# Two of the four evictions of a feed-forward's inner layer moved from ScalarE to VectorE, in the first stage of a three-stage transformer kernel

## The chip, the cores and the metric

The kernel runs on one core of one Trainium2 chip. The metric is the device time of one execution in microseconds; less is better. The core has TensorE (PE) for matrix products, VectorE (DVE), ScalarE (ACT), GpSimd (POOL) and SyncE (SP), each with its own queue of instructions that are carried out in order; semaphores tie the queues together.

## The reference

There are 64 sequences of 64 rows of 128 numbers, 4096 rows in all, in float32. Four blocks follow each other, each added to its input. The first is the one that the change touches: a post-norm transformer layer with self-attention, cross-attention to `ctx` and a feed-forward of inner width 512.

```python
def _L0_xattn_ref(tgt, memory, ...):
    q, k, v = tgt @ in_proj_w.T + in_proj_b            # three products
    sa = softmax(q @ k.T / sqrt(128)) @ v @ out_proj_w.T + out_proj_b
    x = _ln(tgt + sa, g1, be1)
    ca = softmax((x @ wq.T + bq) @ (memory @ wk.T + bk).T / sqrt(128)) @ (memory @ wv.T + bv)
    x = _ln(x + ca, g2, be2)
    ff = relu(x @ w1.T + b1) @ w2.T + b2               # w1 is 512 x 128, w2 is 128 x 512
    return _ln(x + ff, g3, be3)

x = x + _L0_xattn_ref(_layernorm(x), ctx, ...)
x = x + _L0_ffn_ref(_layernorm(x), ...)                # 16 heads, then 8 experts, two per row
x = x + _L1_xattn_ref(_layernorm(x), ctx, ctx, ...)
x = x + _L1_ffn_ref(_layernorm(x), ...)
```

## The kernel before

The 4096 rows are cut into 8 groups of 512 (`NG = 8`), each of four tiles of 128 rows (`GT = 4`). Three stages follow each other: the first block, the second block with its routing and experts, and the last two blocks. The change lies in the first stage alone.

**The pipeline of the first stage.** It runs in 11 passes (`PASSES = NG + 3`), written out by hand for every engine in a function `a_pass(p)`. In pass p four groups are in work: group a = p goes through self-attention, b = p - 1 through cross-attention, c = p - 2 through the feed-forward, d = p - 3 through the last norm. So a pass in which all four are there is one from 3 to 7, and the feed-forward is at work in passes 2 to 9. The order within each engine's `a_pass` is the order of its queue; nothing is scheduled automatically.

**The feed-forward.** TensorE's `up(c, f)` for f = 0 to 3 computes one block of the inner layer, 128 units by 512 rows, into bank 7, 6, 7, 6 (`banks[:, 7 - f % 2, :]`). Each block is taken from its bank into `a_h[:, f, :]` with the bias column `f1` added and negative values cut to zero; in the listing this eviction is `hidden`. When all four are taken, `down(c, 0, 1)` and later `down(c, 2, 3)` compute the outer layer, in bank 7 again. Between them in TensorE's queue stand the second attention's product with the values (`attend(2, b)`), the next group's transposes (`rows_T`) and those of its context (`context_T`, which writes bank 6).

**ScalarE's queue in a pass, before.** q and k of group a, the second norm's rows (`apply(2, c)`), the transposed rows of the first norm, v, transposed rows of the second norm, the second queries, blocks 0 and 1 of the inner layer, the exponentials of the first attention, k2, block 2, the exponentials of the second attention, the next group's first norm (`apply_first`, line 643), v2, block 3, the third norm's rows, the next group's transposed rows and context, the first norm's rows (`apply(1, a)`). All evictions go through `take` (line 678).

**VectorE's queue in a pass, before.** The sum and statistics of the third norm, the shifts of both attentions (`a_shift`: maximum, line 986, and difference, line 990), the statistics of the input two groups ahead (`first_stats`), the attended rows of the first attention (`a_attended`: reciprocal, line 1000, and rows, line 1002) with the statistics of the first norm (`a_stats`, lines 927 to 939), then the same of the second attention, and last two sums for the output.

**GpSimd** computes each norm's reciprocal root (`pool_rstd`, a power in line 413 and a product in line 415) and sums with row vectors (line 474). A norm therefore runs from VectorE to GpSimd to ScalarE, and its transposes to TensorE.

`A["h"]` counts blocks taken from the banks by ScalarE; `A["up"]` counts blocks that TensorE has finished.

Of the kernel before, what the change touches and what calls it, by code (L numbers as in the profile page):

```python
# [17 lines left out]
ALU = mybir.AluOpType  # L18
# [48 lines left out]
def build(nc, io, out):  # L67
    with ExitStack() as ctx:
# [201 lines left out]


        W = sems("w", "turned fused a_in b_in c_in const mask0 masks vec_share shared bias sum sum_all chain ternary bit_T bit_copied")
        A = sems("a", "x_first x_moved ctx0 ctx1 x_T ctx_T src kv q k v qk_out v_out k2 k2_out v2 v2_out s sub p_T p_out pv y y3 n1_T res1 n2_T res2 q1 q1_out up h dn wide out out0 out1")
        L0, LA, L1, L2 = (sems(p, "st rs ap") for p in ("l0", "la", "l1", "l2"))
        HEADS = "q k q_out km v vs s sub p_T ex pv at a_T a_out o"
        H = sems("h", HEADS)
# [397 lines left out]
        def _(act):  # L674
# [28 lines left out]
            def a_pass(p):  # L703
                a, b, c, d = p, p - 1, p - 2, p - 3
                if a < NG:
                    take(a_q[:, :], banks[:, 0, :], "q", a + 1, "qk_out", bias=col("a_q"))
                    take(a_k[:, :], banks[:, 2, :], "k", a + 1, "qk_out", bias=col("a_k"))
                if 0 <= c < NG:
                    apply(2, c, lambda t: a_y2[:, t, :], a_xh2)
                if c == NG - 1:  # L710
                    keep_kv(1, 2)
                if 0 <= b < NG:
                    take(a_res1[:, :], banks[:, 1, :], "n1_T", b + 1, "res1", bias=col("be1"), scale=col("g1"))
                if a < NG:
                    take(a_v[:, :, 0:D], bank_tiles(0), "v", a + 1, "v_out", func=ACT.Copy)
                if 0 <= c < NG:
                    take(a_res2[:, :], banks[:, 6, :], "n2_T", c + 1, "res2", bias=col("be2"), scale=col("g2"))
                if 0 <= b < NG:
                    take(a_q1[:, :], banks[:, 1, :], "q1", b + 1, "q1_out", bias=col("c_q"))
                if 0 <= c < NG:  # L720
                    hidden(c, 0, 1)
                if a < NG:
                    exp(1, a)
                    take(a_k2[:, a % 2, :], banks[:, 1, :], "k2", a + 1, "k2_out", bias=col("c_k"))
                if c == NG - 1:
                    keep_kv(3)
                if 0 <= c < NG:
                    hidden(c, 2)
                if 0 <= b < NG:
                    exp(2, b)  # L730
                if b == NG - 1:
                    keep_kv(0)
                if a + 1 < NG:
                    apply_first(a + 1)
                if a < NG:
                    take(a_v2[:, a % 2, :, 0:D], bank_tiles(0), "v2", a + 1, "v2_out", func=ACT.Copy)
                if 0 <= c < NG:
                    hidden(c, 3)
                if 0 <= d < NG:
                    apply(3, d, lambda t: a_y3[:, t, :], a_xh3)  # L740
                if a + 1 < NG:
                    source(a + 1)
                if a < NG:
                    apply(1, a, lambda t: a_y1[:, t, :], a_xh1)
# [217 lines left out]
        def _(dve):  # L962
# [29 lines left out]
            def a_stats(place, n, y):  # L992
                dve_stats(dve, LA, nth(STATS_3_1_2, place, n), lambda t: y[:, t, :], stats_a[:, place - 1, :, :], a_small(place))

            def a_attended(k, n, rows, y):

                at = nth(BOTH, k, n)
                dve.wait_ge(A["pv"], at + 1)
                over = rc_a[:, k - 1, :]
                step(dve.reciprocal(over.rearrange("p (b u) -> p b u", b=2), banks[:, 4:6, 0:2 * (D + 1)].rearrange("p b (u c) -> p b u c", c=D + 1)[:, :, :, D:D + 1].rearrange("p b u a -> p b (u a)")))  # L1000
                for t in range(GT):
                    dve.scalar_tensor_tensor(out=y[:, t, :], in0=attended_rows(t), scalar=over[:, t:t + 1], in1=rows[:, t, :], op0=ALU.mult, op1=ALU.add).then_inc(A["y"], 1)
                dve.wait_ge(A["y"], (at + 1) * GT)

            def a_pass(p):
# [7 lines left out]
                    a_shift(1, a)  # L1013
                if 0 <= b < NG:
                    a_shift(2, b)
                if a + 2 < NG:
                    first_stats(a + 2)
                if a < NG:
                    dve.wait_ge(A["wide"], nth(WIDE, "bias", a) + 1)
                    a_attended(1, a, a_xb, a_y1)  # L1020
                    a_stats(1, a, a_y1)
# [443 lines left out]
        def _(pe):  # L1465
# [37 lines left out]

            def up(c, f):
                if f >= 2:
                    pe.wait_ge(A["h"], c * FB + f - 1)
                mm(pe, banks[:, 7 - f % 2, :], weight("f1", f), a_res2[:, :]).then_inc(A["up"], 1)

            def down(c, *tiles):
                pe.wait_ge(A["h"], (c + 1) * FB)  # L1510
                for t in tiles:
                    for f in range(FB):
                        last = mm(pe, bank_tiles(7)[:, t, :], a_h[:, f, t * P:(t + 1) * P], w_t[:, BLOCKS.index(("f2", f)), :], start=f == 0, stop=f == FB - 1)
# [16 lines left out]
            def a_pass(p):  # L1530
# [64 lines left out]
                if nxt:  # L1595
                    rows_T(a + 1)
                    if c >= 0:
                        pe.wait_ge(A["h"], (c + 1) * FB)
                    context_T(a + 1)
                if 0 <= c < NG:  # L1600
                    down(c, 2, 3)
# [342 lines left out]
```

## Time and profile before

| | |
|---|---|
| runs before, us | 948.64, 936.73, 946.9 (median 946.9) |
| the profiled execution, us | 944.13 |
| its span from first to last instruction, us | 942.4 |
| TensorE, busy in the span | 719.6 us, 76% |
| VectorE | 595.5 us, 63% |
| ScalarE | 534.4 us, 57% |
| GpSimd | 407.8 us, 43% |
| mean granted clock of TensorE, share of full speed | 0.865 |
| last sum of the first stage written | 226.75 us + 0.69 us |

The span lacks what lies around the instructions, 1.7 us in this execution. Busy shares are means over three stages that have different limits; the first stage is about a quarter of the span.

### The profile page before, as it was taken

The page shows a single profiled execution, that of the slowest core. Times are in us where ns is not written, and L with a number is a line of the kernel's source. Part 1 is how long each engine was busy: PE and PEld are TensorE (multiplying, and loading weights), DVE is VectorE, ACT ScalarE, POOL GpSimd, SP SyncE. Part 2 cuts the span into 40 slices and gives each one's busy share as a digit, 9 for nine tenths or more (in the row PEclk, how much of TensorE's full clock was granted, in tenths as well). Part 3 has the DMA queues.
Part 4 walks back from the last instruction along what each step waited for, and adds up shares of the span by engine and source line. Part 5 has one row for each costly group of instructions (what it writes and reads, how often), then busy time and mean ns, then how long its engine had stood idle before and what let it go on. Part 6 is the DMA issues. An engine that isn't in the chain of part 4 may idle for free.

```text
span 942.4 us, 15361 instructions
## 1 busy us (share of the span) xinstructions
PE 719.6 (76%) x5279; PEld 537.3 (57%) x5287; DVE 595.5 (63%) x1787; ACT 534.4 (57%) x1047; POOL 407.8 (43%) x493
## 2 busy tenths in 40 slices
PE   4688888776699898989823898548878878878733
PEld 3466666544377686676723888515646546546522
DVE  4657776523268888777742443434787788786964
ACT  3677777544546565556412555423486687686653
POOL 4355665421212654444457777487743431120110
PEclk9999999879589988788855999856999799889965
DMA  9200000002200100011112444511101000000000
GB/s 303 65 12 23 23 12 12 12 12 62 51 1 13 35 25 25 23 35 35 36 37 57 107 112 104 152 49 44 32 12 29 23 13 12 1 12 13 1 11 23
DMA packets 37276, 39.08 MB, mean 41 GB/s; under 512 B 5392, under 2 KB 30032, under 8 KB 36944
## 3 DMA queue, kind: packets, MB, share of 16 engines
q1 hardware_dynamic: 30800, 24.70, 9.3%
q0 software_dynamic: 6400, 13.40, 5.4%
q8 instruction: 44, 0.72, 0.3%
q14 instruction: 32, 0.26, 0.1%
HBM read 22.71 MB, written 15.37 MB: 40 GB/s over the span
## 4 chain that ended last, share of the span: by engine, by line
PE 43%; DVE 20%; ACT 17%; POOL 9%; issue 7%; DMA 4%; another core or an unknown queue 0%; DVEq 0%; SPq 0%; ACTq 0%; POOLq 0%
PE banks L1392 36%; PE banks L1388 4%; PE banks L1438 3%; POOL arena L583 3%; DVE mx L945 3%; ACT arena L655 2%; ACT arena L643 2%; POOL arena L612 2%; ACT arena L687 2%; ACT arena L667 2%; ACT arena L678 2%; DMA arena<-xs_scratch,row_i 2%; DVE arena L958 1%; DVE am L1276 1%; DVE arena L947 1%
## 5 line engine op out<-in xcount | busy, mean ns | idle before, releaser
L1392 PE MATMUL banks<-arena 128*128 128x128 f32 (+2 forms) x2592 | 294.0, 352 | 21.7 <-DVE arena L958 12.0
L1392 PEld LDWEIGHTS banks<-arena 128*128 128x128 f32 (+1 forms) x2592 | 234.4, 180 | 78.6 <-issue 37.3
L1388 PE MATMUL banks<-ident,arena 128*128 128x128 f32 x320 | 57.6, 309 | 63.1 <-ACT arena L643 33.6
L667 ACT ACTIVATE arena<-banks 128x512 f32<-128x512 f32 x128 | 67.7, 597 | 60.6 <-PE banks L1438 60.5
L1388 PEld LDWEIGHTS banks<-ident,arena 128*128 128x128 f32 x320 | 41.1, 158 | 86.9 <-issue 52.4
L945 DVE TENSOR_REDUCE mx<-banks 128x16 f32<-128x1024 f32 x64 | 78.0, 1218 | 19.8 <-PE banks L1392 19.2
L1392 PE MATMUL banks<-arena,w_t 128*128 128x512 f32 x160 | 87.4, 650 | 3.2 <-ACT arena L678 1.5
L1438 PE MATMUL banks<-ident,arena 128*128 128x128 f32 x512 | 73.7, 297 | 15.3 <-DVE arena L947 15.0
L1392 PE MATMUL banks<-w_t,arena 128*128 128x128 f32 x448 | 66.6, 304 | 17.5 <-ACT arena L678 9.5
L947 DVE TENSOR_TENSOR arena<-banks,mx 128x1024 f32<-128x1024 f32 x64 | 78.3, 1224 | 2.2
L583 POOL DMA_INDIRECT arena<-xs_scratch,row_i x72 | 68.0, 944 | 23.8 <-issue 19.5
L1392 PEld LDWEIGHTS banks<-w_t,arena 128*128 128x128 f32 x448 | 61.0, 215 | 28.8 <-ACT arena L678 16.2
L544 POOL DMA_INDIRECT xs_scratch<-arena,slot_i x64 | 62.3, 974 | 30.9 <-issue 20.4
L1438 PEld LDWEIGHTS banks<-ident,arena 128*128 128x128 f32 x512 | 62.8, 154 | 21.8 <-DVE arena L947 21.8
L612 POOL DMA_INDIRECT arena<-y_scratch,yp_i x64 | 60.9, 952 | 29.6 <-issue 17.8
L678 ACT ACTIVATE arena<-banks,cols 128x512 f32<-128x512 f32 x80 | 55.8, 701 | 31.2 <-PE banks L1392 29.3
L413 POOL TENSOR_TENSOR small_a<-small_a,minus_half 128x4 f32<-128x4 f32 x24 | 26.5, 1104 | 87.1 <-DVE small_a L939 87.1
L413 POOL TENSOR_TENSOR rstd<-var_e,minus_half 128x4 f32<-128x4 f32 x16 | 17.1, 1069 | 95.4 <-DVE var_e L939 95.3
L474 POOL TENSOR_TENSOR arena<-arena,row_vec 128x512 f32<-128x512 f32 x40 | 50.5, 1270 | 4.5 <-ACT arena L687 1.8
L413 POOL TENSOR_TENSOR small<-small,minus_half 128x4 f32<-128x4 f32 x24 | 24.5, 1021 | 60.8 <-DVE small L939 60.8
L687 ACT ACTIVATE arena<-arena,small_a 128x128 f32<-128x128 f32 x96 | 39.4, 485 | 14.6 <-POOL small_a L415 14.4
L588 POOL TENSOR_TENSOR arena<-x_all,row_vec 128x512 f32<-128x512 f32 x8 | 10.1, 1264 | 83.3 <-DVE arena L1307 83.2
(245 smaller groups left out, 1316.3 us busy)
## 6 DMA issues: line engine op xcount, KB each, us to landing
y_scratch<-arena SPq DMA_DIRECT2D x36, 128.0 KB
ctx_now<-in_ctx SPq DMA_DIRECT2D x8, 256.0 KB, 3.2
x_scratch<-arena SPq DMA_DIRECT2D x8, 256.0 KB, 2.4
x_scratch<-arena SPq DMA_DIRECT2D x16, 128.0 KB, 2.3
out<-arena SPq DMA_DIRECT2D x8, 256.0 KB, 2.3
x_all<-x_scratch SPq DMA_DIRECT2D x2, 896.0 KB, 8.9
arena<-xs_scratch,row_i POOLq DMA_INDIRECT x72
row_vec<-in_rows SPq DMA_DIRECT2D x1, 1024.0 KB, 8.3
```

The costliest lines, as they stand in the source:

```text
L413: gp.tensor_tensor(out=at[4], in0=at[3], in1=minus_half[:, :], op=ALU.pow).then_inc(L["rs"], 1)
L544: gp.indirect_dma_start(out=xs_dram, out_offset=bass.IndirectOffsetOnAxis(ap=slot_i[:, k, t:t + 1], axis=0), in_=xg[:, k, t, :].bitcast(I3 ...
L583: gp.indirect_dma_start(out=gx[:, n % GBUF, t, :].bitcast(I32), out_offset=None, in_=xs_dram, in_offset=bass.IndirectOffsetOnAxis(ap=row_i ...
L612: gp.indirect_dma_start(out=yg[:, f % 2, k, t, :], out_offset=None, in_=y_dram, in_offset=bass.IndirectOffsetOnAxis(ap=yp_i[:, tile:tile + ...
L667: act.activation(pr_T[:, k % 2, g, :, :, :], banks[:, 2 * (k % 2) + g, :].rearrange("p (r u k) -> p r u k", r=2, u=2), ACT.Exp).then_inc(H ...
L678: act.activation(out, b, func, **how).then_inc(A[sem], 1)
L687: act.activation(out[:, t, :], tile(t), ACT.Identity, bias=at[-1][:, t:t + 1], scale=at[4][:, t:t + 1]).then_inc(LA["ap"], 1)
L945: dve.reduce_max(of_unit(mx, k), unit_scores(k), X).then_inc(H["sub"], 1)
L947: dve.tensor_tensor(out=unit_probs(k), in0=unit_scores(k), in1=of_unit(mx, k).unsqueeze(2).to_broadcast([P, 16, SEQ]), op=ALU.subtract).th ...
L1388: last = pe.transpose(bank_tiles(bank)[:, t, :], tiles[:, t, :], ident[:, :])
L1392: return pe.matmul(dst, lhsT, rhs, start=start, stop=stop, skip_group_check=True)
L1438: last = pe.transpose(bank_tiles(2 * c + g)[:, 2 * pair + u, :], pr[:, c, g, pair, 2 * u:2 * u + 2, :].rearrange("p j k -> p (j k)"), iden ...
```

## The change

Blocks 2 and 3 of the inner layer are taken from their banks by VectorE instead of ScalarE. Two calls leave ScalarE's `a_pass`, two enter VectorE's: block 2 between the second attention's shift and `first_stats`, block 3 between `first_stats` and the first attention's attended rows. A new semaphore `A["h_low"]` counts VectorE's blocks, and `A["h"]` now counts two blocks a pass instead of four. `down` waits for both semaphores, `context_T` for the new one alone, and `up(c, 2)` and `up(c, 3)` still for blocks 0 and 1.

```diff
 (ScalarE, a_pass)
-                if 0 <= c < NG:
-                    hidden(c, 2)
                 if 0 <= b < NG:
                     exp(2, b)
...
-                if 0 <= c < NG:
-                    hidden(c, 3)
                 if 0 <= d < NG:
                     apply(3, d, lambda t: a_y3[:, t, :], a_xh3)
 (VectorE)
+            def hidden(c, f):
+                dve.wait_ge(A["up"], c * FB + f + 1)
+                dve.tensor_scalar(out=a_h[:, f, :], in0=banks[:, 7 - f % 2, :], scalar1=col("f1", f), scalar2=0.0, op0=ALU.add, op1=ALU.max).then_inc(A["h_low"], 1)
+
...
                 if 0 <= b < NG:
                     a_shift(2, b)
+                if 0 <= c < NG:
+                    hidden(c, 2)
                 if a + 2 < NG:
                     first_stats(a + 2)
+                if 0 <= c < NG:
+                    hidden(c, 3)
                 if a < NG:
                     dve.wait_ge(A["wide"], nth(WIDE, "bias", a) + 1)
 (TensorE)
             def up(c, f):
                 if f >= 2:
-                    pe.wait_ge(A["h"], c * FB + f - 1)
+                    pe.wait_ge(A["h"], c * 2 + f - 1)
...
             def down(c, *tiles):
-                pe.wait_ge(A["h"], (c + 1) * FB)
+                pe.wait_ge(A["h"], (c + 1) * 2)
+                pe.wait_ge(A["h_low"], (c + 1) * 2)
...
                     if c >= 0:
-                        pe.wait_ge(A["h"], (c + 1) * FB)
+                        pe.wait_ge(A["h_low"], (c + 1) * 2)
                     context_T(a + 1)
```

VectorE's queue before, from the second attention's shift of a full pass to the first attended rows (line 990 is the shift's difference, 927 to 939 the statistics of `first_stats`, 1000 and 1002 the attended rows):

```order
L990 TENSOR_TENSOR arena<-banks,top 64x4x64 [waits a_sub]
L990 TENSOR_TENSOR arena<-banks,top 64x4x64
L927 BN_STATS stats<-x_all 128x6 x4
L930 TENSOR_TENSOR small<-stats 128x4 [waits l0_st]
...
L939 TENSOR_SCALAR small<-small 128x4 [waits l0_st]
L1000 RECIPROCAL rc_a<-banks 128x4 [waits a_pv,a_wide]
L1002 SCALAR_TENSOR_TENSOR arena<-banks,rc_a,arena 128x128 [waits w_chain]
```

The statistics follow the shift at once, and the attended rows follow the statistics. The same place after the change, where the lines stand four lower ahead of the new function and four higher behind it:

```order
L986 TENSOR_TENSOR arena<-banks,top 64x4x64 [waits a_sub]
L986 TENSOR_TENSOR arena<-banks,top 64x4x64
L993 TENSOR_SCALAR arena<-banks,cols 128x512 [waits a_up]
L923 BN_STATS stats<-x_all 128x6 x4
L926 TENSOR_TENSOR small<-stats 128x4 [waits l0_st]
...
L935 TENSOR_SCALAR small<-small 128x4 [waits l0_st]
L993 TENSOR_SCALAR arena<-banks,cols 128x512 [waits a_up]
L1000 RECIPROCAL rc_a<-banks 128x4 [waits a_pv,a_wide]
L1002 SCALAR_TENSOR_TENSOR arena<-banks,rc_a,arena 128x128 [waits w_chain]
```

Both evictions (line 993) now stand in VectorE's queue, each with its own wait for TensorE's block. ScalarE's queue before, from k2 to the third norm's rows (678 is `take`, 693 the second attention's exponentials, 643 `apply_first`, 687 the third norm's rows):

```order
L678 ACTIVATE arena<-banks,cols 128x512 [waits a_k2]
L678 ACTIVATE arena<-banks,cols 128x512 [waits a_up]
L693 ACTIVATE arena<-banks 64x4x64 [waits a_p_T]
L693 ACTIVATE arena<-banks 64x4x64
L643 ACTIVATE arena<-x_all,small 128x128 [waits l0_rs]
L643 ACTIVATE arena<-x_all,small 128x128 x3
L678 ACTIVATE arena<-banks 128x4x128 [waits a_v2]
L678 ACTIVATE arena<-banks,cols 128x512 [waits a_up]
L687 ACTIVATE arena<-arena,small_a 128x128 [waits la_rs]
```

The same place after the change:

```order
L678 ACTIVATE arena<-banks,cols 128x512 [waits a_k2]
L693 ACTIVATE arena<-banks 64x4x64 [waits a_p_T]
L693 ACTIVATE arena<-banks 64x4x64
L643 ACTIVATE arena<-x_all,small 128x128 [waits l0_rs]
L643 ACTIVATE arena<-x_all,small 128x128 x3
L678 ACTIVATE arena<-banks 128x4x128 [waits a_v2]
L687 ACTIVATE arena<-arena,small_a 128x128 [waits la_rs]
```

The two rows that waited for `a_up` are gone, and v2 is followed at once by the third norm's rows.

## Rows read from the trace of the kernel before

**Rows 1.** Chain that ended last, one pass (start, length in us, what).

```profile
89.77 1.38 POOL small_a L413
...
103.69 1.18 ACT arena L678 x2
...
111.33 1.38 POOL small_a L413
```

**Rows 2.** Timeline of that pass (start, length, engine, line; idle before and who ended it).

```profile
98.60 0.87 DVE L990 TENSOR_TENSOR arena<-banks,top 64x256 f32<-64x256 f32 x2
...
99.58 1.02 PE L1392 MATMUL banks<-arena,w_t 128*128 128x512 f32 x2
...
101.84 1.02 POOL L413 TENSOR_TENSOR small<-small,minus_half 128x4 f32<-128x4 f32 x1 [0.93 <-DVE small L939]
...
102.67 1.02 PE L1392 MATMUL banks<-arena,w_t 128*128 128x512 f32 x2
...
102.94 0.18 DVE L1000 RECIPROCAL rc_a<-banks 128x4 f32<-128x4 f32 x1 [1.18 <-PE banks L1392]
...
104.92 2.05 PE L1392 MATMUL banks<-w_t,arena 128*128 128x128 f32 x16 [1.23 <-ACT arena L678]
...
106.04 0.17 DVE L939 TENSOR_SCALAR small_a<-small_a 128x4 f32<-128x4 f32 x1
...
106.81 1.06 PE L1392 MATMUL banks<-arena 128*128 128x129 f32 x8
...
107.97 0.18 DVE L1000 RECIPROCAL rc_a<-banks 128x4 f32<-128x4 f32 x1 [1.76 <-PE banks L1392]
...
109.31 1.64 ACT L687 ACTIVATE arena<-arena,small_a 128x128 f32<-128x128 f32 x4
```

**Rows 3.** VectorE's groups by line and shape, whole span (busy us, mean ns).

```profile
L947 DVE TENSOR_TENSOR arena<-banks,mx 128x1024 f32<-128x1024 f32 x64 | 78.3, 1224 | 2.2
...
L1261 DVE SCALAR_TENSOR_TENSOR arena<-banks,am,row_vec 128x512 f32<-128x512 f32 x32 | 23.0, 746 | 13.0 <-remote 11.7 <-PE banks L1392 1.2
...
L1206 DVE TENSOR_SCALAR arena<-banks,cols 128x256 f32<-128x256 f32 x36 | 19.4, 538 | 0.0
...
L1010 DVE TENSOR_TENSOR arena<-banks,arena 128x512 f32<-128x512 f32 x8 | 5.5, 683 | 0.9 <-PE banks L1392 0.9
```

**Rows 4.** Timeline of passes 7, 8 and 9, around the fourth block.

```profile
168.43 0.69 ACT L678 ACTIVATE arena<-banks,cols 128x512 f32<-128x512 f32 x1 [1.11 <-PE banks L1392]
...
172.22 0.18 DVE L1000 RECIPROCAL rc_a<-banks 128x4 f32<-128x4 f32 x1 [1.31 <-PE banks L1392]
...
188.17 1.02 PE L1392 MATMUL banks<-arena,w_t 128*128 128x512 f32 x2
...
190.28 0.69 ACT L678 ACTIVATE arena<-banks,cols 128x512 f32<-128x512 f32 x1
...
191.03 2.05 PE L1392 MATMUL banks<-w_t,arena 128*128 128x128 f32 x16 [1.83 <-ACT arena L678]
...
215.05 3.84 PE L1392 MATMUL banks<-w_t,arena 128*128 128x128 f32 x32 [0.78 <-ACT arena L678]
```

**Rows 5.** Timeline, GpSimd beside VectorE: a sum and a statistic; a power and attended rows.

```profile
99.63 1.28 POOL L474 TENSOR_TENSOR arena<-x_all,row_vec 128x512 f32<-128x512 f32 x1
...
100.42 0.51 DVE L930 TENSOR_TENSOR small<-stats 128x4 f32<-128x4 f32 x1
...
43.98 1.01 POOL L413 TENSOR_TENSOR small_a<-small_a,minus_half 128x4 f32<-128x4 f32 x1 [2.66 <-DVE small_a L939]
44.03 1.13 DVE L1002 SCALAR_TENSOR_TENSOR arena<-banks,rc_a,arena 128x128 f32<-128x128 f32 x4
```

**Rows 6.** Timeline of TensorE at the start of pass 8.

```profile
178.97 1.12 PE L1388 MATMUL banks<-ident,arena 128*128 128x128 f32 x4 [4.29 <-ACT arena L687]
...
179.88 3.62 PE L1392 MATMUL banks<-arena,w_t 128*128 128x512 f32 x4
```

**Rows 7.** Stretches: length, busy us of PE, PEld, DVE, ACT, POOL; granted clock, DMA.

```profile
177.00:178.00 1.00, 0.00 (x0) 0.00 (x0) 0.96 (x4) 0.73 (x2) 0.97 (x2) 0.50 0.22 68
```

More of the change, by code:

```diff
@@ L272, in build @@
         W = sems("w", "turned fused a_in b_in c_in const mask0 masks vec_share shared bias sum sum_all chain ternary bit_T bit_copied")
-        A = sems("a", "x_first x_moved ctx0 ctx1 x_T ctx_T src kv q k v qk_out v_out k2 k2_out v2 v2_out s sub p_T p_out pv y y3 n1_T res1 n2_T res2 q1 q1_out up h dn wide out out0 out1")
+        A = sems("a", "x_first x_moved ctx0 ctx1 x_T ctx_T src kv q k v qk_out v_out k2 k2_out v2 v2_out s sub p_T p_out pv y y3 n1_T res1 n2_T res2 q1 q1_out up h h_low dn wide out out0 out1")
         L0, LA, L1, L2 = (sems(p, "st rs ap") for p in ("l0", "la", "l1", "l2"))
```

## The prediction

> **What bounds the kernel now.** I read the chain of work that ended last first, because the change moves 16 evictions of well under a microsecond and only their place decides. In the middle of the first stage the chain repeats every 21.56 us: GpSimd's power for the second norm starts at 89.77 and again at 111.33 [rows 1]. From there it goes through ScalarE (the norm's rows), TensorE (its transposes, queries, scores, blocks of the inner layer), a stretch of ScalarE, TensorE's outer layer, VectorE's attended rows of the second attention and their statistics, and back to GpSimd. The stretch of ScalarE ends with two evictions at 103.69 [rows 1]; the second is the fourth block of the inner layer.
>
> The timeline of that pass shows why it is there [rows 2]. TensorE finishes the fourth block at 102.67 + 1.02 = 103.69. ScalarE, behind the next group's first norm in its queue, begins v2 only then and is done with the fourth block at 103.69 + 1.18 = 104.87 [rows 1]. TensorE waits 1.23 us and starts the outer layer at 104.92. Behind it stands the second attention's product with the values (106.81 + 1.06 = 107.87), for which VectorE has waited 1.76 us when its reciprocal starts at 107.97. VectorE is not the limit here: it also waited 1.18 us ahead of its first attended rows at 102.94.
>
> So ScalarE's backlog is on the path, but little of it can be won: the fourth block cannot be taken before TensorE has made it, and the new taker needs about as long.
>
> **The change part by part: price of one eviction on VectorE.** The trace has no such instruction in this shape. Nearest rows [rows 3]: a sum from a bank over 128x512 takes 0.683 us (line 1010); the same width with a per-partition scalar operand 0.746 us (line 1261); a tensor-scalar from a bank with two such operands 0.538 us over half the width (line 1206). Lines 947 and 1010 differ by 0.541 us for 512 columns, so 256 more columns bring line 1206 to 0.81 us. The new instruction has one per-partition operand (the bias) and an immediate. I take 0.75 us, from line 1261, which has one as well; the ends are 0.68 and 0.81. ScalarE's was 0.69 [rows 4].
>
> On this price a rule of the Trainium skill speaks against the move. VectorE: DVE Perf Modes, in its section on the TRN2 errata, gives 120 cycles plus one per column at 0.96 GHz for VectorE from a bank into SBUF, and 172 plus one per column at 1.2 GHz for ScalarE: my estimate from it is 0.66 us against 0.57 us, so the slower engine would get the work. By 0.66 us the sum below would come to about 941.8 us. The row of ScalarE does not show its advantage: it is no shorter than line 1010.
>
> **Passes 2 to 6, the third block.** VectorE's shift ends at 98.60 + 0.87 = 99.47; the block is finished at 99.58 + 1.02 = 100.60 [rows 2]. VectorE now waits there and takes it from 100.65 to 101.40. Queued behind that wait are the input's statistics, which end just ahead of GpSimd's power at 101.84. They took at most 101.84 - 99.47 = 2.37 us and now end by 103.77, about when the fourth block arrives. Their result is wanted only in the next pass. The third block itself costs nothing: no one waits for it ahead of the fourth.
>
> **Passes 2 to 6, the fourth block.** It is finished at 103.69, VectorE takes it from 103.75 to 104.50, and TensorE starts the outer layer 0.05 us later, as it did behind ScalarE (104.87 to 104.92): 104.55 instead of 104.92, 0.37 us earlier. TensorE's line would then finish the second attention's product at 107.50. But the first attended rows and their statistics are now queued behind the fourth block. From the reciprocal at 102.94 to the last statistic at 106.04 + 0.17 = 106.21 they take 3.27 us. Starting at 104.50 they end at 107.77, later than TensorE's line, and the second reciprocal can start at 107.77 instead of 107.97. The pass wins the smaller of the two, **0.20 us**; the ends of the price make it 0.27 and 0.14. What is late next is VectorE itself: its 1.76 us of waiting is used up. GpSimd's power and product for the first norm move 1.56 us later with those statistics, the power then ending at about 107.77 + 1.02 = 108.8 with a short product (line 415) to follow; ScalarE began that norm's rows at 109.31 [rows 2], so it still finds them ready. Five passes (2 to 6) give 1.0 us.
>
> **Pass 7** has no next group, so ScalarE was free: it took the fourth block at 168.43 as soon as it was there [rows 4]. VectorE takes it to 169.18, its 3.27 us end at 172.45, and the second reciprocal stood at 172.22: **0.23 us lost**.
>
> **Pass 8** has no first attention. The fourth block is finished at 188.17 + 1.02 = 189.19, but ScalarE, behind exponentials and two copies for a later stage, took it at 190.28, and the outer layer started at 191.03 after 1.83 us of waiting. VectorE has nothing queued there and takes it from 189.24 to 189.99; the outer layer starts at 190.04: **0.99 us won**.
>
> **Pass 9.** The wait ahead of the outer layer is 0.78 us, one eviction and its hand-over, behind ScalarE [rows 4]; with 0.75 us instead of about 0.69 us it is **0.06 us lost**.
>
> ScalarE gives up 16 evictions, some 11 us of busy time, of which everything but the above lay beside other work. No DMA moves, and what follows the first stage only shifts.
>
> **The sum.** 1.0 - 0.23 + 0.99 - 0.06 = 1.70 us less than 944.13: **942.4 us**. The profiled execution stands 2.8 us under the median of the three runs but next to the mean of all four executions (944.1), so I leave it there. With 0.68 us the gain is 5 x 0.27 - 0.16 + 1.06 + 0.01 = 2.26 us, with 0.81 us it is 5 x 0.14 - 0.29 + 0.93 - 0.12 = 1.22 us: 941.9 to 942.9.
>
> **The rivals.** *GpSimd holds VectorE (slower).* In passes 2 to 5 the input's statistics now end by 103.77, so GpSimd's power (1.02 us) can lie right over the fourth block. For it: a statistic of two SBUF inputs took 0.51 us, where the last one of such a group takes 0.17 us [rows 2], and ended at 100.93, when GpSimd's sum ended at 100.91 [rows 5]. Against it: the attended rows, which read a bank, ran under a power at 43.98 in 1.13 us, and the power took its usual 1.01 us [rows 5]. If the block were held to 104.4 to 104.8, it would end at 105.15 to 105.55, VectorE's line at 108.4 to 108.8: 0.45 to 0.85 us lost in each of four passes. With pass 6 (+0.2), 7, 8 and 9 as above that is 0.9 to 2.5 us slower than before, about **945.8 us**. It decides from a block that ends after 104.70, the second reciprocal's old start less 3.27 us.
>
> The Trainium skill, SBUF — State Buffer, section "Who interferes with whom", lists tensor-scalar among the VectorE instructions that can lock GpSimd out in a two-port mode, but says that one with at most one SBUF input outside those modes does not contend. The attended rows agree with the second half; by it this rival is worth nothing.
>
> *The clock does not fall in pass 8 (faster).* Ahead of pass 8 TensorE idles 4.29 us, its granted clock is at 0.50, that is 1.2 GHz, by 177, and the next products take 1.12 us for four transposes, and 3.62 us for four records of 128x512 [rows 6, 7], where two such records take 1.02 us at 2.4 GHz [rows 2]. The change moves the first norm's transposes, which lie ahead of that idle time, about 1.5 us later into it (104.50 - 102.94, as in the full passes). If that kept the clock at 2.4 GHz, the transposes would save half of 1.12 us and the records 3.62 - 2 x 1.02 = 1.58 us, some 2.1 us more: **940.3 us**. Against it: the engine still does only four transposes in five microseconds.
>
> *VectorE's line eats the gain.* If hand-overs between its instructions add 0.2 us, the five full passes win nothing and only pass 8 counts: 0.99 - 0.43 - 0.06 = 0.5 us, pass 7 losing 0.2 more, **943.6 us**. For it: VectorE's line ends 0.27 us behind TensorE's in the sum already. Against it: 3.27 us is a measured length that holds its own hand-overs.
>
> That the change does not do what it says is excluded by the order of the queues: line 993 stands twice in each pass of VectorE.
>
> **How the numbers follow.** Forecast 0.62, VectorE's line eats it 0.17, clock 0.13, GpSimd 0.08. All four lie within 6 us; the runs of one kernel before spread over 11.9 us, more than any of them. Shifted by the forecast, that spread is 935.0 to 946.9; with the slower rival above I give 936 to 948. A few per cent tell, here 2% or 19 us, from no change, and no case comes near that: within 2% 0.96, and 0.02 on each side for scatter.
>
> **What would show it.** In the changed profile: full passes 21.3 to 21.4 us apart on GpSimd's line 413; line 993 at 0.75 us; TensorE's wait ahead of the outer layer near 0.85 us instead of 1.23; no wait on VectorE ahead of the second reciprocal, and ScalarE waiting longer for the next group's transposes; about 1 us less of TensorE's wait in pass 8. The prediction is wrong if line 993 is stretched beside GpSimd, or if the passes get longer because the second reciprocal starts later than before.

## The result and the profile after

The changed kernel takes 939.52 us (median of 20 runs, 931.52 to 945.55), the kernel before 944.06 us (median of 20, 936.73 to 948.64). The ratio is 0.9956 with a 95% interval of 0.9937 to 0.9976: 4.2 us less, by the interval 2.3 to 5.9 us. The forecast of 942.4 us has the right sign and lies 2.9 us above the measured median; the 1.7 us that it gave for the gain is less than half of 4.2 and below the interval. Executions over 1.5% above the fastest of their kernel (945.55 us is one) are left out of the ratios and, in the experiments below, of counts, medians and means.

The profiled execution took 934.63 us with a span of 932.9 us. That is 9.5 us under the span before, over twice what the runs give, and only 1.5 us of it are gone by the last sum of the first stage. I do not read the rest as an effect of the change: one pair of executions differs by that much without one. The first stage is compared below from GpSimd's power for the second norm in pass 1 to that last sum, since the passes between are free of what happens at the start, where this execution was 2.7 us late: that power starts at 49.89 us here and at 47.17 us before. The granted clock (third figure from the end) was low at the start of this execution,

```profile
22.00:24.00 2.00, 2.00 (x6) 1.10 (x6) 1.54 (x11) 0.76 (x2) 0.24 (x1) 0.54 1.05 290
```

and not in that of the kernel before:

```profile
22.00:24.00 2.00, 2.00 (x17) 1.75 (x15) 0.56 (x4) 1.92 (x5) 1.22 (x2) 1.00 1.05 290
```

This goes with the execution and not with the change: of the 13 traces here, six have such a fall between 20 and 36 us, of both kinds of kernel, and their power of pass 1 starts at 48.6 to 49.9 us; in the other seven it starts at 46.8 to 47.6. Every time of a whole execution below can hold this difference of up to 3 us.

The chain of work that ended last, in the changed kernel, in one full pass and at the stage's end (start, length, what):

```profile
91.84 1.38 POOL small_a L413
...
113.09 1.38 POOL small_a L413
...
224.48 0.70 DVE arena L1032
```

A full pass takes 21.25 us instead of 21.56 [rows 1]. The timeline of that pass, for the rows that answer to [rows 2]:

```profile
101.67 1.02 PE L1396 MATMUL banks<-arena,w_t 128*128 128x512 f32 x2
...
102.73 0.75 DVE L993 TENSOR_SCALAR arena<-banks,cols 128x512 f32<-128x512 f32 x1 [1.17 <-PE banks L1396]
...
104.75 1.02 PE L1396 MATMUL banks<-arena,w_t 128*128 128x512 f32 x2
...
105.36 1.02 POOL L413 TENSOR_TENSOR small<-small,minus_half 128x4 f32<-128x4 f32 x1 [2.39 <-DVE small L935]
105.64 0.60 ACT L678 ACTIVATE arena<-banks 128x512 f32<-128x512 f32 x1
105.81 0.75 DVE L993 TENSOR_SCALAR arena<-banks,cols 128x512 f32<-128x512 f32 x1 [0.52 <-PE banks L1396]
...
106.48 0.17 DVE L1000 RECIPROCAL rc_a<-banks 128x4 f32<-128x4 f32 x1
...
106.71 2.02 PE L1396 MATMUL banks<-w_t,arena 128*128 128x128 f32 x16 [0.94 <-DVE arena L993]
...
108.56 1.06 PE L1396 MATMUL banks<-arena 128*128 128x129 f32 x8
...
109.57 0.17 DVE L935 TENSOR_SCALAR small_a<-small_a 128x4 f32<-128x4 f32 x1
...
109.73 0.18 DVE L1000 RECIPROCAL rc_a<-banks 128x4 f32<-128x4 f32 x1
```

The fourth block is finished at 105.77 and taken from 105.81, when ScalarE has just begun v2 (105.64). TensorE's wait ahead of the outer layer falls from 1.23 to 0.94 us. The second reciprocal no longer waits for TensorE alone: the first norm's statistics end at 109.74 and the second attention's product at 109.62. From the fourth block's end to that reciprocal it is 3.96 us (109.73 - 105.77) instead of 4.28 (107.97 - 103.69, [rows 2]): 0.32 us, which is the pass's gain.

The new group of the changed kernel (busy us, mean ns; idle before and who ended it):

```profile
L993 DVE TENSOR_SCALAR arena<-banks,cols 128x512 f32<-128x512 f32 x16 | 12.0, 751 | 25.7 <-PE banks L1396 25.6
```

Passes 7 to 9 of the changed kernel, the rows that answer to [rows 4, 6] and two places at which TensorE's products are slow:

```profile
169.55 0.75 DVE L993 TENSOR_SCALAR arena<-banks,cols 128x512 f32<-128x512 f32 x1 [2.33 <-PE banks L1396]
...
173.48 0.18 DVE L1000 RECIPROCAL rc_a<-banks 128x4 f32<-128x4 f32 x1
...
180.23 1.12 PE L1392 MATMUL banks<-ident,arena 128*128 128x128 f32 x4 [2.97 <-ACT arena L687]
...
184.55 1.75 PE L1396 MATMUL banks<-arena 128*128 128x128 f32 x8
...
191.11 0.75 DVE L993 TENSOR_SCALAR arena<-banks,cols 128x512 f32<-128x512 f32 x1 [0.55 <-PE banks L1396]
...
192.00 2.02 PE L1396 MATMUL banks<-w_t,arena 128*128 128x128 f32 x16 [0.94 <-DVE arena L993]
...
202.27 1.33 PE L1396 MATMUL banks<-kv_all,w_t 128*128 128x512 f32 x2 [3.81 <-ACT kv_all L745]
...
207.15 1.98 PE L1396 MATMUL banks<-arena,w_t 128*128 128x512 f32 x4 [0.99 <-ACT arena L678]
```

The same three places of the kernel before that were not shown:

```profile
183.29 1.14 PE L1392 MATMUL banks<-arena 128*128 128x128 f32 x8
...
201.32 2.07 PE L1392 MATMUL banks<-kv_all,w_t 128*128 128x512 f32 x2 [3.81 <-ACT kv_all L749]
...
206.94 3.78 PE L1392 MATMUL banks<-arena,w_t 128*128 128x512 f32 x4 [0.99 <-ACT arena L678]
```

In pass 8 TensorE waits 0.94 instead of 1.83 us ahead of the outer layer, as forecast, but its scores at the pass's start take 1.75 instead of 1.14 us. In pass 9 the same 3.81 us of idle time end alike in both kernels, and then the same products take 1.33 instead of 2.07 and 1.98 instead of 3.78 us. The granted clock of those stretches (third figure from the end), in the changed kernel:

```profile
202.00:203.00 1.00, 0.73 (x2) 0.49 (x3) 0.16 (x1) 0.70 (x2) 0.77 (x1) 1.00 0.00 0
...
203.00:206.00 3.00, 3.00 (x13) 2.36 (x11) 0.00 (x0) 0.66 (x2) 2.84 (x4) 0.51 0.03 5
206.00:210.00 4.00, 3.01 (x9) 1.42 (x9) 0.00 (x0) 2.47 (x4) 1.31 (x2) 0.94 0.00 0
```

and in the kernel before:

```profile
201.00:202.00 1.00, 0.68 (x1) 0.50 (x2) 0.17 (x1) 0.74 (x2) 0.72 (x1) 0.50 0.00 0
...
203.00:206.00 3.00, 2.95 (x13) 2.36 (x11) 0.00 (x0) 0.87 (x2) 2.92 (x3) 0.50 0.02 5
206.00:210.00 4.00, 3.06 (x4) 1.52 (x5) 0.00 (x0) 1.57 (x3) 0.35 (x1) 0.50 0.00 0
```

Behind an equal wait the clock fell only once TensorE was at work again, at about 203, and was back at 2.4 GHz soon after 206 in the changed kernel; in the kernel before it was down when the work began and still at 1.2 GHz at 210. So the stage's gain has two parts, here in microseconds between GpSimd's powers for the second norm (passes 1, 7, 8) and the last sum:

| section | forecast | before | after | difference |
|---|---|---|---|---|
| power of pass 1 to that of pass 7 | -0.77 | 128.41 | 126.95 | -1.46 |
| to that of pass 8 | -0.99 | 21.85 | 21.54 | -0.31 |
| to the last sum | +0.06 | 28.59 | 26.10 | -2.49 |
| all | -1.70 | 178.85 | 174.59 | -4.26 |

### The profile page after: what moved, and what is told of

The parts are those of the page before. It is cut to its first block, busy times and chain, and to the rows that moved or that the text cites. A ratio compares the mean times of both kernels' runs of the same rounds, so it can differ in the third digit from the quotient of the medians.

```text
span 932.9 us, 15385 instructions
## 1 busy us (share of the span) xinstructions
PE 710.7 (76%) x5287; PEld 530.1 (57%) x5287; DVE 606.5 (65%) x1803; ACT 525.7 (56%) x1031; POOL 408.5 (44%) x493
## 4 chain that ended last, share of the span: by engine, by line
PE 45%; DVE 22%; ACT 15%; POOL 7%; issue 6%; DMA 5%; DVEq 0%; SPq 0%; ACTq 0%; POOLq 0%
PE banks L1396 37%; PE banks L1392 4%; PE banks L1442 3%; DVE mx L941 3%; DMA arena<-xs_scratch,row_i 3%; ACT arena L655 2%; ACT arena L667 2%; POOL arena L612 2%; ACT arena L687 2%; DVE arena L1002 2%; POOL arena L583 2%; DVE arena L943 1%; DVE arena L954 1%; ACT arena L643 1%; DVE stats_a L923 1%
## 5 line engine op out<-in xcount | busy, mean ns | idle before, releaser
L1392 PE MATMUL banks<-ident,arena 128*128 128x128 f32 x320 | 55.9, 302 | 63.1 <-ACT arena L643 34.2
L1392 PEld LDWEIGHTS banks<-ident,arena 128*128 128x128 f32 x320 | 39.9, 154 | 85.6 <-issue 51.0
L1442 PE MATMUL banks<-ident,arena 128*128 128x128 f32 x512 | 70.9, 290 | 18.0 <-DVE arena L943 17.6
L1396 PE MATMUL banks<-w_t,arena 128*128 128x128 f32 x448 | 63.0, 293 | 15.4 <-DVE arena L993 7.5
L1442 PEld LDWEIGHTS banks<-ident,arena 128*128 128x128 f32 x512 | 60.5, 149 | 24.6 <-DVE arena L943 24.6
L1396 PEld LDWEIGHTS banks<-w_t,arena 128*128 128x128 f32 x448 | 57.5, 205 | 26.7 <-issue 15.3
L678 ACT ACTIVATE arena<-banks,cols 128x512 f32<-128x512 f32 x64 | 44.9, 706 | 27.4 <-PE banks L1396 26.2
```

What stands on the lines that cost most here:

```text
L1392: last = pe.transpose(bank_tiles(bank)[:, t, :], tiles[:, t, :], ident[:, :])
L1396: return pe.matmul(dst, lhsT, rhs, start=start, stop=stop, skip_group_check=True)
L1442: last = pe.transpose(bank_tiles(2 * c + g)[:, 2 * pair + u, :], pr[:, c, g, pair, 2 * u:2 * u + 2, :].rearrange("p j k -> p (j k)"), iden ...
```

## The experiments

**The first stage alone, before and after.** Everything behind the first stage is left out and its rows go straight to the output, in both kernels alike:

```diff
-                sp.dma_start(x1_dram[n * G:n * G + G, :]...
+                sp.dma_start(out_rows[n * G:n * G + G, :]...
...
+            return        # on each engine, behind its last pass
```

> The first stage of the kernel before, alone: its result rows go straight to the output, and the second and third stage are left out. It is the measure for the runs that follow. Both theories: full passes 21.56 us apart, last sum of the stage at about 226 us in the profile as in the whole kernel, give or take the 2 us that the clock moves in passes 8 and 9. Its time is compared with those of the other first-stage kernels, not with the whole kernel.

> The first stage of the changed kernel, alone. Theory 1 (the queues alone give the stage some 2 us: 0.31 us in each of five full passes, 0.1 lost in pass 7, up to 1 us in pass 8, nothing in pass 9; what the whole kernel shows beyond that is the granted clock, which falls at other places in each execution): 1.5 to 2.5 us less than the first stage before, with a spread of the single runs of 2 us or more. Theory 2 (the change itself gives the stage 4 us or more, most of it in pass 9): 4 us or more less, in nearly every run.

Medians 234.6 us (5 runs, 232.41 to 234.84) and 229.52 us (6 runs, 227.71 to 230.37): 5.1 us between the medians, 4.8 between the means. The two profiled executions differ by 6.65 us, of which 2.64 lie ahead of pass 1's power (49.40 and 46.76; the clock fell at the start of the first) and 4.07 between it and the last sum. The two theories differed on whether the stage itself wins some 2 us or 4 and more; by that section it wins 4.1, and later stages are not needed for the measured gain. The second half of theory 1, that the clock's share is chance from execution to execution, is not borne out: the mean granted clock was 0.956 to 0.963 in the executions before and 0.963 to 0.977 in those after, 0.970 or more in six of seven. It does vary between executions of one kernel, though, and the traced execution of the changed stage is the fastest of its set. The traces repeat those of the whole kernels: here are the powers of passes 7 and 8 and the first row of the stage's last sum, before,

```profile
177.82 1.38 POOL L415 TENSOR_TENSOR small_a<-small_a,minus_half 128x4 f32<-128x4 f32 x1 [3.28 <-DVE small_a L942]
...
199.55 1.39 POOL L415 TENSOR_TENSOR small_a<-small_a,minus_half 128x4 f32<-128x4 f32 x1 [11.84 <-DVE small_a L942]
...
228.06 0.69 DVE L1031 TENSOR_TENSOR arena<-arena,row_vec 128x512 f32<-128x512 f32 x1 [4.47 <-ACT arena L689]
```

and after:

```profile
173.71 1.38 POOL L415 TENSOR_TENSOR small_a<-small_a,minus_half 128x4 f32<-128x4 f32 x1 [1.97 <-DVE small_a L938]
...
195.26 1.39 POOL L415 TENSOR_TENSOR small_a<-small_a,minus_half 128x4 f32<-128x4 f32 x1 [11.64 <-DVE small_a L938]
...
221.35 0.69 DVE L1035 TENSOR_TENSOR arena<-arena,row_vec 128x512 f32<-128x512 f32 x1 [4.47 <-ACT arena L689]
```

Pass 9 and the end take 28.51 and 26.09 us, as in the whole kernels (28.59 and 26.10). But theory 2, that the change itself does this, is not shown by it either: what moved in pass 9 was the granted clock, which the next pair takes out.

**Products of no use while TensorE idles.** Seven products are put into TensorE's two idle times, ahead of pass 8 (4.28 us in the first stage before) and in pass 9 (3.81 us), and fill most of them:

```diff
 (TensorE, a_pass)
+                if b == NG - 1:
+                    pe.wait_ge(A["v2_out"], NG)
+                    warm(0, 3)          # three products of 128x512 into bank 0
                 if 0 <= c < NG:
                     pe.wait_ge(LA["ap"], (nth(APPLY_2_3_1, 2, c) + 1) * GT)
...
-                    context_kv(1, 2)
+                    context_kv(1)
+                    pe.wait_ge(A["p_out"], (nth(BOTH, 2, NG - 1) + 1) * 2)
+                    warm(3, 4)          # four into bank 3
+                    context_kv(2)
```

> First stage of the kernel before, alone, with seven products of no use added on TensorE: three ahead of the second norm's transposes in pass 8 and four between the second and third context product in pass 9, where it otherwise idles about 4 us. Theory 3 (what the stage wins beyond the queues' 2.3 us comes from the clock, which falls at another point of passes 8 and 9 in the changed kernel): the granted clock stays at 1.00 through both passes, and this stage is about 5 us shorter than the first stage before without them (2 us in pass 8, 3 us in pass 9). If the clock has no part: no shorter, or longer by the added products.

> First stage of the changed kernel, alone, with the same seven products. Theory 3: 2.0 to 2.6 us less than the first stage before with the products (1.46 us up to pass 7 as in the traces, 0.9 in pass 8, nothing in pass 9), instead of the 4.4 us between the two without them. If pass 9 wins by something other than the clock: still 4 us or more.

Medians 226.88 us (5 runs, 226.68 to 228.37) and 224.66 us (5 runs, 224.3 to 227.37). The first stage before wins 7.7 us by seven products whose results nothing uses; the changed one 4.9. By the traces, from the power of pass 1 to the last sum, these are 5.17 and 3.36 us (178.66 to 173.49, 174.59 to 171.23); the rest lies at the start. The distance between the two kernels falls from 5.1 to 2.2 us by medians, from 4.8 to 2.0 by means, and from 4.07 to 2.26 in that section. In both traces the clock holds through these passes; the stretch before,

```profile
170.00:220.00 50.00, 42.39 (x230) 28.55 (x229) 20.69 (x85) 24.65 (x51) 19.16 (x21) 1.00 0.06 16
```

and after:

```profile
170.00:220.00 50.00, 42.72 (x230) 29.00 (x231) 26.18 (x99) 21.17 (x44) 19.17 (x21) 1.00 0.06 17
```

The same powers and the last sum with the products, before,

```profile
175.51 1.38 POOL L415 TENSOR_TENSOR small_a<-small_a,minus_half 128x4 f32<-128x4 f32 x1 [3.29 <-DVE small_a L942]
...
195.64 1.39 POOL L415 TENSOR_TENSOR small_a<-small_a,minus_half 128x4 f32<-128x4 f32 x1 [10.22 <-DVE small_a L942]
...
220.58 0.69 DVE L1031 TENSOR_TENSOR arena<-arena,row_vec 128x512 f32<-128x512 f32 x1 [4.47 <-ACT arena L689]
```

and after:

```profile
176.79 1.38 POOL L415 TENSOR_TENSOR small_a<-small_a,minus_half 128x4 f32<-128x4 f32 x1 [1.97 <-DVE small_a L938]
...
196.00 1.39 POOL L415 TENSOR_TENSOR small_a<-small_a,minus_half 128x4 f32<-128x4 f32 x1 [9.28 <-DVE small_a L938]
...
221.07 0.69 DVE L1035 TENSOR_TENSOR arena<-arena,row_vec 128x512 f32<-128x512 f32 x1 [4.47 <-ACT arena L689]
```

Pass 8 now takes 20.13 and 19.21 us, 0.92 less; pass 9 and the end 24.94 and 25.07, 0.13 more. With passes 2 to 7 (128.42 and 126.95, from the power of pass 1 at 47.09 and 49.84) the queues alone give 2.26 us. Theory 3 holds: of the 4.1 us between the first-stage traces without the products some 1.8 are the clock's, the smaller part. The Trainium skill, TensorE: Matmul & The Clock Gate, section "HAM oscillation — how this bites in real kernels", tells of kernels that run at the low rate because idle gaps of TensorE keep bringing it back. Both runs here agree: without the products the clock fell around both idle times, with them it read 1.00 from 170 to 220 us.

**One block at a time.** The third block alone is taken by VectorE, then the fourth alone; the other goes back to its old place on ScalarE:

```diff
 (the third alone; the fourth alone is the mirror image)
 (VectorE)
                     first_stats(a + 2)
-                if 0 <= c < NG:
-                    hidden(c, 3)
 (ScalarE)
                     take(a_v2[:, a % 2, :, 0:D], bank_tiles(0), "v2", a + 1, "v2_out", func=ACT.Copy)
+                if 0 <= c < NG:
+                    hidden(c, 3)
...              # TensorE's waits count 3 + 1 instead of 2 + 2
```

> First stage alone; only the third block is taken by VectorE, the fourth by ScalarE at its old place behind v2. Theory 1 (what counts is when the fourth block is taken): ScalarE is free of the third block, so its first norm and v2 move up by up to the 0.18 us that the second attention's exponentials then start earlier, and the fourth block with them; 0.1 to 0.2 us less in each full pass, pass 7 unchanged, pass 8 some 0.2 less or unchanged: 0.5 to 1.2 us less in all. If the third block on VectorE matters by itself: no gain, since VectorE waits for it.

> First stage alone; only the fourth block is taken by VectorE, the third by ScalarE at its old place. Theory 1: as good as the whole change within 0.3 us a pass, full passes 21.25 us apart, because the outer layer waits for the fourth block alone. If the move of the third block is needed for the gain: full passes between 21.4 and 21.56 us.

Medians 230.35 us (5 runs, 229.44 to 231.54) for the third alone and 229.68 us (5 runs, 227.53 to 230.81) for the fourth alone. Full passes take 21.44 us in the first,

```profile
89.59 1.38 POOL L415 TENSOR_TENSOR small_a<-small_a,minus_half 128x4 f32<-128x4 f32 x1 [3.44 <-DVE small_a L940]
...
111.03 1.38 POOL L415 TENSOR_TENSOR small_a<-small_a,minus_half 128x4 f32<-128x4 f32 x1 [3.45 <-DVE small_a L940]
```

and 21.24 us in the second:

```profile
89.43 1.38 POOL L415 TENSOR_TENSOR small_a<-small_a,minus_half 128x4 f32<-128x4 f32 x1 [1.98 <-DVE small_a L940]
...
110.67 1.38 POOL L415 TENSOR_TENSOR small_a<-small_a,minus_half 128x4 f32<-128x4 f32 x1 [1.97 <-DVE small_a L940]
```

So the fourth block makes the whole gain of a full pass, and the move of the third adds nothing to it. By passes the third alone did what was expected (0.12 us each), but the stage won 4.2 us by medians where 0.5 to 1.2 were expected. In the two traces 2.1 us of that lie ahead of pass 1's power (47.26 against 49.40) and only 2.0 behind it: passes 2 to 7 are 0.65 us shorter, pass 8 is 0.6 us longer than in the first stage before (22.29 against 21.73 between the powers), and pass 9 with the end 1.9 us shorter (26.57 against 28.51). So the shorter pass 9 comes also to a version with hardly any gain in its queues. The fourth alone missed its expectation the other way in pass 8: 20.27 us, 1.28 less than with both blocks moved (21.55), and its section of 173.66 us is 0.9 us shorter than theirs; here too the clock came back sooner, in pass 8.

**The fourth block taken twice.** VectorE's line is made longer by one eviction of the same shape:

```diff
             def hidden(c, f):
                 dve.wait_ge(A["up"], c * FB + f + 1)
+                if f == 3:
+                    dve.tensor_scalar(out=spare[:, :], in0=banks[:, 7 - f % 2, :], ...)
                 dve.tensor_scalar(out=a_h[:, f, :], ...
```

> First stage of the changed kernel, alone; VectorE takes the fourth block twice, first into a spare tile that nothing reads, then as before. It adds 0.67 to 0.75 us to VectorE's line. If VectorE's line and TensorE's line both end the pass, as the trace of the changed kernel has it: 0.7 us longer in each of passes 2 to 7, full passes 21.9 to 22.0 us apart, and as much in passes 8 and 9. If VectorE has slack left: less than 0.3 us a pass.

Median 234.59 us (4 runs, 233.22 to 235.79), 5.1 us over the changed first stage. The two evictions and the powers of that trace:

```profile
91.91 1.38 POOL L416 TENSOR_TENSOR small_a<-small_a,minus_half 128x4 f32<-128x4 f32 x1 [1.99 <-DVE small_a L939]
...
105.88 0.75 DVE L998 TENSOR_SCALAR spare<-banks,cols 128x512 f32<-128x512 f32 x1 [0.52 <-PE banks L1403]
106.55 0.74 DVE L999 TENSOR_SCALAR arena<-banks,cols 128x512 f32<-128x512 f32 x1
...
113.82 1.38 POOL L416 TENSOR_TENSOR small_a<-small_a,minus_half 128x4 f32<-128x4 f32 x1 [1.98 <-DVE small_a L939]
```

A full pass takes 21.91 us, 0.66 more, just the 0.67 us by which the second eviction starts after the first. There is no slack on VectorE's line. Passes 8 and 9 were expected to lose as much each; pass 8 lost 0.36 us (21.91 against 21.55) and pass 9 with the end 1.2 (27.29 against 26.09). The trace also shows that VectorE starts an instruction 0.08 us before the row of the one ahead ends (105.88 + 0.75 = 106.63 against 106.55), which the forecast's sum did not have.

**The fourth block on ScalarE, ahead of v2, with the products.** VectorE takes the third:

```diff
 (ScalarE)
+                if 0 <= c < NG:
+                    hidden(c, 3)
                 if a < NG:
                     take(a_v2[:, a % 2, :, 0:D], bank_tiles(0), "v2", a + 1, "v2_out", func=ACT.Copy)
...              # VectorE's call for block 3 goes; TensorE's waits are counted to match
```

> First stage alone with the seven products; VectorE takes the third block, ScalarE the fourth, ahead of v2 instead of behind it. Theory 1: with the third block gone and v2 behind it, ScalarE is free when the fourth block is there, and VectorE has no eviction ahead of the attended rows: the second reciprocal can start 0.1 to 0.2 us sooner than in the whole change, full passes 21.05 to 21.2 us apart, pass 7 as before the change; 0.5 to 1.2 us less than the changed kernel's first stage with the products. If the place of the eviction on ScalarE does not matter: no better than the third block alone, 21.45 us a pass.

Median 224.83 us (5 runs, 224.37 to 226.98), no better than 224.66 us. The passes did what was expected:

```profile
88.62 1.38 POOL L415 TENSOR_TENSOR small_a<-small_a,minus_half 128x4 f32<-128x4 f32 x1 [3.13 <-DVE small_a L940]
...
109.73 1.38 POOL L415 TENSOR_TENSOR small_a<-small_a,minus_half 128x4 f32<-128x4 f32 x1 [3.12 <-DVE small_a L940]
```

21.11 us each, 0.14 less than the whole change, and 126.16 us from pass 1 to pass 7 against 126.95. Pass 8 gives it back: 19.99 us against 19.21, since ScalarE does two copies there first (184.95 to 186.03) and takes the fourth block only from 185.92. I had left pass 8 out of the expectation.

**Both together, in the whole kernel.** ScalarE takes the fourth block ahead of v2 up to pass 7, VectorE in passes 8 and 9, with the products. Against the version just above:

```diff
 (ScalarE)
-                if 0 <= c < NG:
+                if 0 <= c and a < NG:
                     hidden(c, 3)
 (VectorE)
                     first_stats(a + 2)
+                if a >= NG and c < NG:
+                    hidden(c, 3)
...              # TensorE's waits are counted to match
```

> The whole kernel with the seven products; VectorE takes the third block in every pass; ScalarE takes the fourth ahead of v2 up to pass 7, and VectorE takes it in passes 8 and 9, where ScalarE is behind with copies. By the first-stage traces: 8.4 us less than the kernel before (5.2 by the products, 2.3 by the whole change, 0.8 by the fourth block's place), a ratio of 0.989 to 0.993, faster than both kernels.

> The first stage of that kernel alone. Full passes 21.1 us apart as with the fourth block ahead of v2, pass 8 19.2 us as in the whole change with the products, pass 9 24.9 to 25.1: 170.3 us from the power of pass 1 to the last product of the stage on VectorE, against 171.2 and 171.1 of its two parents.

> The whole kernel before, with the seven products of no use in passes 8 and 9 and nothing else changed. Theory 3 (the clock): the 5.2 us that its first stage won with them in the traces, 941 to 943 us measured beside a kernel before of about 946, or as much less where that is faster; so more than the change under study wins by itself. If later stages give it back through their own clock: less than 3 us.

The whole kernel so changed takes 931.45 us (6 runs) beside 943.85 us for the kernel before on the same chip (15 runs): ratio 0.9867, interval 0.9824 to 0.9911, 12.5 us less, and by that the fastest here. It won 4 us more than expected; the interval reaches down to 8.4 us, which was expected. In its trace the section from the power of pass 1 to the last sum is 8.40 us shorter than before (170.45 against 178.85). The products alone in the kernel before give 937.61 us, ratio 0.9936, interval 0.9903 to 0.9969, 6.0 us where 5.2 were expected; the interval of the change under study, 0.9937 to 0.9976, overlaps it, so which of the two is worth more is not decided. Its trace misses on one point, that the clock holds: it fell in pass 8 all the same, and the section is 174.98 us, 3.9 less than before where 5.2 were expected.

```profile
182.00:186.00 4.00, 4.00 (x10) 1.88 (x11) 0.46 (x4) 1.93 (x3) 3.27 (x5) 0.57 0.00 0
```

The first stage of the combined kernel alone is 225.69 us in the median of 3 runs (224.37 to 226.49), no better than its parents. In its trace the section from the power of pass 1 to the last sum is 170.45 us (48.56 to 219.01), as expected (170.3), so queues and clock in the passes are as planned. Ahead of them pass 1's power came at 47.55 us in the whole kernel's trace and at 48.56 here, where the clock fell at the start (0.50 from 32 to 34 us).

## Why the prediction was right, and where it was not

The measured 939.52 us lies in the stated range, but that range was the scatter of single runs and would have held a kernel without any gain as well. What the runs bear out is the account of passes 2 to 8 in the queues; the size of the gain came from elsewhere too.

**What bounds the kernel: right.** ScalarE's backlog ahead of the fourth block was on the path. With the fourth block alone on VectorE the full pass is as short as with both.

**The price of one eviction: right.** 0.751 us over 16 instructions, where 0.75 was taken from line 1261 [rows 3]. The estimate of 0.66 us from the Trainium skill's formula (VectorE: DVE Perf Modes, the section on the TRN2 errata) is too low for this instruction; its order of the two engines agrees, with 0.751 against 0.69 us for ScalarE [rows 4]. (With 0.66 us the prediction's sum gives 941.7 us, not 941.8.)

**Passes 2 to 6, the third block: right.** VectorE waits 1.17 us for it, takes it, and has the statistics done at 105.28, ahead of the fourth block at 105.77.

**Passes 2 to 6, the fourth block: right in mechanism, the term of 0.20 us too small; it measured 0.32.** I added the eviction's 0.75 us to the 3.27 us of attended rows and statistics end to end. VectorE's instructions overlap by 0.08 us at the seams, and its line took 3.92 us from 105.81 to 109.73, not 4.02. TensorE's line gained less than the 0.37 us expected: it started 0.15 us behind VectorE's eviction (106.56 to 106.71), not 0.05 as behind ScalarE, and won 0.29. Full passes are 21.25 us apart, just under the 21.3 to 21.4 that were to show it. The two lines end nearly together, the doubled eviction costs its full 0.66 us, and nothing more can be won there without shortening both.

**Pass 7: right**, 0.14 us lost (21.26 us between the powers against 21.12), where 0.23 stood; the rows overlap there as well (169.55 + 0.75 = 170.30 against a next start at 170.22).

**Pass 8: the wait right, the pass not.** TensorE's wait fell by 0.89 us as forecast (0.99), and the pass won 0.92 us where the clock held. In the kernels without the products it won 0.31 and 0.18 us only: TensorE's products at its start stayed slow for longer, the scores taking 1.75 instead of 1.14 us (whole kernels). The forecast moved the first norm's transposes into the idle time ahead of pass 8 in a rival only, as a chance of winning; it did the reverse.

**Pass 9: the step that failed.** The prediction priced it as one eviction against another, +0.06 us. With the clock held it is +0.13. Without, it is -2.4 to -2.5 us, the largest single term of the result, and it comes from the granted clock behind a wait of 3.81 us that the change leaves alone. The step had read its neighbourhood only from the fourth block on and had not looked at the clock ahead of it, though the same fall had been seen in pass 8 [rows 6, 7]. So the total of 1.7 us was mis-sized by these terms of gain: +0.69 in passes 2 to 7, -0.68 in pass 8, +2.55 in pass 9, together the 4.26 of the table. That the first two cancel is chance.

**The rivals.** *GpSimd holds VectorE* fell: its power from 105.36 to 106.38 lies over the fourth block, and both kept their length (1.02 and 0.75 us). The Trainium skill's rule (SBUF — State Buffer, "Who interferes with whom") agrees: the instruction reads a bank and only a bias from SBUF. *The clock does not fall in pass 8* fell too (TensorE's products there are as slow as before, 1.12 and 3.62 us), and was the right quantity in the wrong pass. *VectorE's line eats the gain* fell: the line takes 0.1 us less than summed, not 0.2 more.

**What stays open.** Why the clock comes back sooner in pass 9 of the changed kernel behind the same wait is not settled. It did so in the whole kernel, its first stage, and with the third or fourth block alone, and in neither trace of the kernel before without the products; at the power of pass 8 the two whole kernels stand only 1.77 us apart, counted from pass 1's. Whether the clock falls before or after the work begins again does not decide it: with the fourth block alone it was down when the work began, as before the change (0.50 from 198 to 199 us), and back at 1.00 from 202 all the same. What was shown is that the difference in pass 9 vanishes when TensorE is kept at work. Also open is the combined kernel's 4 us beyond its first-stage sum; the interval does not exclude that they are scatter.

## What to carry to other kernels

An eviction on the path is worth moving when its engine is behind with other work, and what it wins is the smaller of the gains of every line that meets again afterwards; sum such a line from its starts, not from lengths laid end to end. When a change shifts work against idle times of TensorE of three or four microseconds, the granted clock behind them can be worth nearly as much as the queues (1.8 of 4.1 us here): look at it in every pass that has one, not only where the change cuts. Where a stage's gain is in question, cut the stage out and hold the clock with products of no use, and the queues' share shows by itself. Compare the same section of two traces as well as whole times: here the start alone moved a whole time by up to 3 us.

## What the runs showed of the hardware that was not expected

- Seven float32 products of 128x512 that nothing reads made passes 8 and 9 of the first stage before 5.2 us shorter (178.66 to 173.49 us from the power of pass 1 to the last sum) and the whole kernel 6.0 us (ratio 0.9936).
- After equal idle times of 3.81 us TensorE's clock was back at 2.4 GHz soon after 206 us in one kernel and still at 1.2 GHz at 210 us in another, 2.5 us of difference in the pass.
- At the start of an execution the clock fell between 20 and 36 us in six traces of 13, and the power of pass 1 then started at 48.6 to 49.9 us instead of 46.8 to 47.6.
- TensorE started 0.15 us after VectorE's eviction ended, against 0.05 us after ScalarE's.
- VectorE's tensor-scalar from a bank took 0.75 us also under a power on GpSimd.
